# The order of work around the four routings, and the banks of two small results

### What does this kernel compute?

```python
x = x + attention(_layernorm(x))           # heads 8, depth 3, 4 circuits
x = x + ffn(_layernorm(x))

def _entangle(state, gates):               # three times, for q and for k
    new = ctrl * rot + (1.0 - ctrl) * s2   # ctrl = |s1|**2
    ...
pattern = einsum('bsid,bsjd->bsij', conj(qa), ka)
scores = abs(mod) ** 2 * SCALING
amps = sqrt(softmax(scores) + 1e-12)
weighted = einsum('bsij,bsjd->bsid', w, vq)
amp = clip(abs(weighted * coh), 1e-6, 1.0) # and the sign: the kernel's amplitudes
final = sum over circuits of sup_w[c] * corrected
out = real(final) @ W_out.T + b_out

def _route(x, gate_w, gate_bias):
    scores = sigmoid(x @ gate_w.T)
    group_scores = sum of the top 2 of each of 8 groups (scores + gate_bias)
    4 best groups, then the 8 best experts inside them (top_k)
    weights = 2.5 * scores / sum(scores)
expert_out = (silu(x @ gw.T) * (x @ uw.T)) @ dw.T   # for the experts picked
```

### What does the change do?

The counts of chunk 0 go into the free part of bank 7, where its ranks are; the pattern of the last chunk goes into bank 3, with a wait on its q state in place of one on an amplitude. In the stage with w == 1 `groups` goes ahead of `norms`, and the places of chunk 0 ahead of the entangling. Behind the stages the places of chunks 1 and 2 go ahead of amplitudes, the routing of chunk 2 ahead of all amplitudes of chunk 3, and for the last chunk logits, sigmoid, scores and groups go ahead of the first expert step's product. `sums_back` of the last chunk is split around a transposition.

```diff
--- before.py
+++ after.py
@@ -735,8 +735,11 @@
         def places_bank(m):
             return 7 if m == 0 else 5
 
-        def counts_bank(m):
-            return 0 if m == 0 else 4
+        def counts_of(m):
+            return bank[7][:, S * NE:(S + 1) * NE] if m == 0 else bank[4][:, 0:NE]
+
+        def pattern_bank(b):
+            return 3 if b == NCHUNK - 1 else 6
 
         def logits_bank(r):
             return 5 if r == NCHUNK - 2 else 1
@@ -1231,8 +1234,11 @@
                 old, tiles = m % 2, slice(m * S, (m + 1) * S)
                 bk, mine = bank[places_bank(m)], sel[:, m % 2 * S:(m % 2 + 1) * S, :].bitcast(F32)
                 rank_ps = bk[:, 0:S * NE].rearrange("p (i e) -> p i e", i=S)
-                here, counts = pos[:, tiles, :], bank[counts_bank(m)][:, 0:NE]
-                dve.wait_ge(count_ps, m + 1)
+                here, counts = pos[:, tiles, :], counts_of(m)
+                if m == 0:
+                    dve.wait_ge(place_ps, 1)
+                else:
+                    dve.wait_ge(count_ps, m + 1)
                 if old:
                     v.scalar_tensor_tensor(out=filled[:, 1, :], in0=counts, scalar=1.0 / P,
                                            in1=filled[:, 0, :], op0=ALU.mult, op1=ALU.add).then_inc(count_ready, 1)
@@ -1388,14 +1394,17 @@
                 project(f)
                 if f + 1 < NCHUNK:
                     moments(f + 1, st, mv, rt, var1)
+                if w == 1:
+                    groups()
                 norms(f)
                 encode(f)
                 if w == 1:
-                    groups()
                     experts_picked(0)
                 if w is not None:
                     amplitudes(w, 2)
                     amplitudes(w, 3)
+                if w == 1:
+                    places(0)
                 if f + 1 < NCHUNK:
                     one_over_deviation(f + 1, rt, std, rstd, std1)
                     sign_values(f)
@@ -1405,8 +1414,6 @@
                 entangle(f, 0, "k")
                 pattern_less_max(b)
                 controls(f, 1)
-                if w == 1:
-                    places(0)
                 entangle(f, 1)
                 if w == 1:
                     controls(f, 2)
@@ -1460,9 +1467,9 @@
 
             groups()
             experts_picked(NCHUNK - 3)
+            places(1)
             for k in range(4):
                 amplitudes(NCHUNK - 2, k)
-            places(1)
             owners(0)
             pattern_square(NCHUNK - 1)
             pattern_max(NCHUNK - 1)
@@ -1474,27 +1481,27 @@
             normalise(NCHUNK - 2)
             probabilities(NCHUNK - 1)
             scores(NCHUNK - 2)
+            groups()
+            experts_picked(NCHUNK - 2)
             amplitudes(NCHUNK - 1, 0)
             amplitudes(NCHUNK - 1, 1)
-            groups()
+            places(2)
             amplitudes(NCHUNK - 1, 2)
             amplitudes(NCHUNK - 1, 3)
-            experts_picked(NCHUNK - 2)
-            places(2)
             residual(NCHUNK - 1)
             moments(NCHUNK - 1, st2, mv2, rt2, var2)
             normalise(NCHUNK - 1)
             hidden, other_tiles = tiles_vector(dve)
+            scores(NCHUNK - 1)
+            groups()
             hidden(0, 0)
-            scores(NCHUNK - 1)
+            experts_picked(NCHUNK - 1)
             hidden(1, 1)
-            groups()
+            slots(3)
             hidden(2, 0)
-            experts_picked(NCHUNK - 1)
+            rows_of_slots(3)
             hidden(3, 1)
-            slots(3)
             hidden(4, 0)
-            rows_of_slots(3)
             hidden(5, 1)
             owners(1)
             tile_columns(1)
@@ -1555,7 +1562,7 @@
 
             def pattern_squares(b):
                 act.wait_ge(pat_ps, b + 1)
-                a_.activation(psq[:, :, :, :].rearrange("p n v h -> p (n v h)"), bank[6][:, :], ACT.Square)\
+                a_.activation(psq[:, :, :, :].rearrange("p n v h -> p (n v h)"), bank[pattern_bank(b)][:, :], ACT.Square)\
                     .then_inc(psq_ready, 1)
 
             def exponentials(b):
@@ -1597,9 +1604,12 @@
                     magnitudes(w, 2)
                     magnitudes(w, 3)
                 norms(f)
+                if w == 1:
+                    pattern_squares(b)
                 encoded(f)
                 gains(f, 0)
-                pattern_squares(b)
+                if w != 1:
+                    pattern_squares(b)
                 if w is not None:
                     measured(w)
                 state_squares(f, 1)
@@ -1659,8 +1669,8 @@
             exponentials(NCHUNK - 1)
             deviation(NCHUNK - 2, rt2, stdb, var2, std2)
             transposed(NCHUNK - 2, xn2T, bank[5], xn2T_ps, xn2T_ready)
+            sigmoid(NCHUNK - 2)
             amplitudes(NCHUNK - 1)
-            sigmoid(NCHUNK - 2)
             for k in range(4):
                 magnitudes(NCHUNK - 1, k)
             measured(NCHUNK - 1)
@@ -1668,8 +1678,8 @@
             first_tiles, second_tiles, other_tiles = tiles_scalar(act)
             transposed(NCHUNK - 1, xn2T, bank[4], xn2T_ps, xn2T_ready)
             first_tiles()
+            sigmoid(NCHUNK - 1)
             second_tiles()
-            sigmoid(NCHUNK - 1)
             other_tiles()
 
         @block.tensor
@@ -1746,11 +1756,13 @@
                 if half == 0:
                     pe.wait_ge(k_loaded, b * 64 + 64)
                     pe.wait_ge(q_loaded, b * 64 + 64)
-                    if has_before(b):
+                    if b == NCHUNK - 1:
+                        pe.wait_ge(state_ready["q"], NCHUNK * 6)
+                    elif has_before(b):
                         pe.wait_ge(amp_ready, b * 4 - 3)
                 for n in range(half * P // 2, (half + 1) * P // 2):
                     n4, n1 = 2 * (n // 64) + n % 2, n % 64 // 2
-                    ins = t.matmul(bank[6][32 * n4:32 * n4 + 32, n1 * 16:n1 * 16 + 16],
+                    ins = t.matmul(bank[pattern_bank(b)][32 * n4:32 * n4 + 32, n1 * 16:n1 * 16 + 16],
                                    kbd[:, :, :, n].rearrange("p s h -> p s h"), qs[:, :, :, n],
                                    start=True, stop=True)
                 if half:
@@ -1778,8 +1790,6 @@
                 pe.wait_ge(ex_ready, b * 4 + 4)
                 if has_before(b):
                     pe.wait_ge(mix_ready, b)
-                if b == 2:
-                    pe.wait_ge(place_ready, 1)
                 for g in range(4):
                     for a in range(2):
                         ins = t.matmul(bank[7][32 * g:32 * g + 32, 0:P], pair_sum[:, 16 - 16 * a:48 - 16 * a],
@@ -1787,14 +1797,16 @@
                                        start=a == 0, stop=a == 1)
                 ins.then_inc(z_sum, 1)
 
-            def sums_back(b):
-                pe.wait_ge(rz_ready, b + 1)
-                if has_before(b):
-                    pe.wait_ge(x1_ready, b)
-                for g in range(8):
+            def sums_back(b, part=range(8)):
+                if part[0] == 0:
+                    pe.wait_ge(rz_ready, b + 1)
+                    if has_before(b):
+                        pe.wait_ge(x1_ready, b)
+                for g in part:
                     ins = t.matmul(bank[g // 4][:, g % 4 * P:(g % 4 + 1) * P], pair_back[:, g, :], rz[:, :],
                                    start=True, stop=True)
-                ins.then_inc(rz_ps, 1)
+                if part[-1] == 7:
+                    ins.then_inc(rz_ps, 1)
 
             def weigh(b, r):
 
@@ -1816,6 +1828,8 @@
 
                 if not has_before(b):
                     pe.wait_ge(tables_ready, 1)
+                if b == 1:
+                    pe.wait_ge(place_ready, 1)
                 for k, (m, _) in enumerate(QUARTERS):
                     pe.wait_ge(amp_ready, b * 4 + max(k, 1) + 1)
                     ins = t.matmul(bank[7][32 * m:32 * m + 32, :], circ_sum[:, :], amp[:, m, :],
@@ -1847,7 +1861,7 @@
                 bk = bank[places_bank(m)]
                 if m == 0:
                     pe.wait_ge(tri_ready, 1)
-                    pe.wait_ge(mix_ready, 2)
+                    pe.wait_ge(amp_ready, 6)
                 elif m == 1:
                     pe.wait_ge(state_ready["k"], NCHUNK * 6)
                 else:
@@ -1855,8 +1869,7 @@
                 pe.wait_ge(sel_ready, m + 1)
                 mine = sel[:, m % 2 * S:(m % 2 + 1) * S, :]
                 for i in range(S):
-                    ins = t.matmul(bank[counts_bank(m)][:, 0:NE], ones_r[:, :], mine[:, i, :], start=i == 0,
-                                   stop=i == S - 1)
+                    ins = t.matmul(counts_of(m), ones_r[:, :], mine[:, i, :], start=i == 0, stop=i == S - 1)
                 ins.then_inc(count_ps, 1)
                 t.matmul(bk[:, 0:S * NE], upper_r[:, :], mine.rearrange("p i e -> p (i e)"), start=True, stop=False)
                 for i in range(S - 1):
@@ -1888,10 +1901,13 @@
                     encode(f)
```

(14 more changed lines are left out.)

### What did one profiled run look like?

How to read it: one execution, slowest core, us unless ns; L and a number is a source line. 1 busy time by engine, 2 the same in 40 slices (tenths; PEclk the granted TensorE clock), 3 DMA queues, 4 the chain that set the end, 5 groups by cost and what they waited for, 6 DMA issues and landing times.

```text
span 531.3 us, 12132 instructions
## 1 busy us (share of the span) xinstructions
PE 430.2 (81%) x3688; PEld 350.7 (66%) x3689; DVE 364.2 (69%) x1008; ACT 270.4 (51%) x483; POOL 304.3 (57%) x364
## 2 busy tenths in 40 slices
PE   5494898999988894947438689999999999999930
PEld 2242845874676354837137679999999999997520
DVE  5887255686689898964954935888666666666742
ACT  5882466458635662024115457777656566663200
POOL 8830220023120077777777777877777775777774
PEclk9699589859975898667657989999999999999975
DMA  8239939858892149489582546767777776754142
GB/s 199 48 129 221 257 123 295 109 177 309 229 273 15 41 127 231 88 224 332 170 257 83 156 149 221 232 209 236 217 227 230 226 229 211 228 174 153 43 113 55
DMA packets 107996, 96.20 MB, mean 181 GB/s; under 512 B 34482, under 2 KB 82866, under 8 KB 107954
## 3 DMA queue, kind: packets, MB, share of 16 engines
q1 hardware_dynamic: 94290, 61.95, 43.7%
q0 software_dynamic: 12800, 33.57, 19.2%
q10 hardware_dynamic: 864, 0.14, 0.2%
HBM read 44.25 MB, written 51.38 MB: 180 GB/s over the span
## 4 chain that ended last, share of the span: by engine, by line
PE 55%; DVE 23%; DMA 9%; ACT 7%; issue 4%; SPq 1%; POOL 1%; POOLq 0%; DVEq 0%
PE bank L646 14%; PE bank L666 10%; PE bank L627 5%; PE bank L657 5%; PE bank L1753 4%; DMA yin<-y_rows 2%; PE bank L1733 2%; DMA vbd<-slot_rows,rows 2%; PE bank L1811 2%; DMA y_rows<-mix 1%; PE bank L1821 1%; DVE x L543 1%; DMA kbd<-k_strips 1%; DVE wall L1105 1%; PE bank L1795 1%
## 5 line engine op out<-in xcount | busy, mean ns | idle before, releaser
L99 POOL DMA_INDIRECT slot_rows<-xn,rows x128 | 130.9, 1023 | 70.1 <-issue 38.1
L427 POOL DMA_INDIRECT vbd<-slot_rows,rows x128 | 127.7, 997 | 43.9 <-issue 30.8
L646 PE MATMUL bank<-wall,amp 128*128 x512 | 90.9, 322 | 7.1 <-DVE sh_hid L512 4.3
L646 PEld LDWEIGHTS bank<-wall,amp 128*128 128x128 f32 x512 | 79.5, 196 | 8.5 <-issue 8.3
L924 POOL DMA_DIRECT2D slot_rows<-pos x32 | 17.4, 561 | 91.2 <-ACT wall L1530 56.9
L512 DVE TENSOR_TENSOR sh_hid<-ex,bank 128x176 f32<-128x176 f32 x128 | 42.5, 336 | 37.6 <-ACT ex L447 30.8
L666 PE MATMUL bank<-wall,amp 88*128 x512 | 67.7, 275 | 0.5 <-DVE qs L518 0.5
L666 PEld LDWEIGHTS bank<-wall,amp 88*128 88x128 f32 x512 | 62.4, 192 | 1.3 <-issue 1.2
L438 ACT ACTIVATE amp<-bank 128x512 f32<-128x512 f32 x64 | 38.1, 596 | 32.8 <-PE bank L627 32.8
L447 ACT ACTIVATE ex<-bank 128x176 f32<-128x176 f32 x128 | 40.5, 317 | 24.0 <-PE bank L646 22.8
L1753 PEld LDWEIGHTS bank<-qs,kbd 128*32 128x32 f32 x1024 | 47.0, 208 | 8.4 <-DMA kbd<-k_strips 5.4
(11 more groups left out here) (273 smaller groups left out, 711.4 us busy)
## 6 DMA issues: line engine op xcount, KB each, us to landing
slot_rows<-pos POOLq DMA_DIRECT2D x32, 512.0 KB, 5.7
kbd<-slot_rows SPq DMA_DIRECT2D x64, 256.0 KB
slot_rows<-qs SPq DMA_DIRECT2D x64, 256.0 KB
wall<-in_wpack SPq DMA_DIRECT2D x22, 256.0 KB
q_strips<-wall SPq DMA_DIRECT2D x16, 256.0 KB
qs<-q_strips SPq DMA_DIRECT2D x16, 256.0 KB
k_strips<-wall SPq DMA_DIRECT2D x8, 256.0 KB, 3.5
kbd<-k_strips SPq DMA_DIRECT2D x16, 128.0 KB, 6.5
```

The costliest lines, as they stand in the source:

```text
L99: g.indirect_dma_start(out=slots_d[m // 2][:, :], out_offset=at_k, in_=xn2[:, i, :], in_offset=None)\
L427: nc.gpsimd.indirect_dma_start(out=back[:, m % BACK, :], out_offset=None, in_=slots_d[q // 2][:, :], in_offset=at_k).then_inc(back_in[m % ...
L646: ins = t.matmul(bank[bk + n // 2][:, n % 2 * 2 * NI:(n % 2 + 1) * 2 * NI], slot_xT[:, r4 % 2, n * P:(n + 1) * P], up_cols[:, :, bass.ds(a ...
```

### What were the times without the change?

| | us |
|---|---|
| median of three runs (530.83 to 531.69) | 531.34 |
| span of the profiled execution | 531.3 |
| TensorE matmul busy (81% of the span) | 430.2 |
| VectorE busy (69%) | 364.2 |
| GpSimd busy (57%) | 304.3 |
| ScalarE busy (51%) | 270.4 |
| TensorE busy in 320 to 340, of 20.00 | 20.00 |
| VectorE busy in 180 to 220, of 40.00 | 36.79 |

### Faster or slower?

The kernel now needs 2.0% more time.

The changed kernel takes 542.44 us (median of six runs, 540.91 to 544.38) against 531.36 us beside it: 1.0205 times as long, 95% interval 1.0174 to 1.0237. It is slower, by some 11 us where 3.7 were forecast, and 542.44 lies above the forecast range (529.0 to 539.5). The interval is clear of 1, but it leaves open whether the loss is more or less than 2%.

A forecast was written before the change was run, and what follows sets the result against it. Bound: a serial walk between VectorE's routing, TensorE's short steps and memory round trips, until expert steps run back to back. Terms 3 - 1.6 + 5 - 2 made about 4, taken as 3.7: 535.0 us, range 529.0 to 539.5.

The forecast's parts named there:

- the last routing: Last chunk: logits and groups run early yet hold back the first expert steps, which go one by one; minus 2 us.
- the circuit sum of chunk 2: Chunk 2: the sum waits for amplitudes behind chunk 1's places, ending some 3 us later, and the next round trip too.
- the split: Before chunk 3's weighing: splitting the sums' way back hides half of the 3.30 us wait at 239.20; minus 1.6 us.
- That the end follows the start of the back-to-back expert steps: Whole kernel: the end follows the start of the expert steps, from which TensorE is full; no size of its own.
- an early first scatter buys little: GpSimd: starting the first scatter earlier alone buys little, as it still waits 4.46 us on the expert steps' pace.
- The start of chunk 2's weighing: Middle stage: chunk 0's places fill idle VectorE time, but TensorE's second entangling step starts behind them; counted as nothing.
- The circuit sum of chunk 3: Chunk 3: the sum stands behind the rest of a routing and a set of places, partly paid by a head start; plus 5.
- The strongest way to the other side: Last routing gains more, amplitudes hide in waits, steps begin up to 4 us sooner, GpSimd's wait used up: 527.5 us; faster 0.25.

### Why the prediction went the right way and fell short

The main cause: in two places amplitudes were put behind routing work on VectorE, and the circuit sum, with the round trip through memory and all that follows, waits for them. With both sets of amplitudes put back in front and the rest of the change kept, the kernel took 530.5 us, 0.9978 times before (0.995 to 1.0005), where the changed kernel took 542.44 us, 1.0205 times. Alone, putting back those of chunk 2 gave 535.9 us, and those of chunk 3 538.58 us.

The forecast named this cause, but its terms, 3 - 1.6 + 5 - 2, make 4.4 us, of which it took 3.7. The same terms, read from the traces up to the start of the back-to-back expert steps, make 11.48. Three of them failed by 2 to 3 us each: the last routing, the circuit sum of chunk 2 and the split.

- **That the end follows the start of the back-to-back expert steps, and that an early first scatter buys little:** right. The scatters began 10 us earlier (174.62 instead of 184.70) and then waited for rows; a late gather moved from 447.76 to 457.33 with the steps. In the kernel with both amplitudes first the scatters still began at 176.03, and the time was that of before.
- **The start of chunk 2's weighing, counted as nothing:** 0.51 us late, which is within the scatter of single executions.
- **The circuit sum of chunk 2 ends some 3 us later:** the mechanism was right, the size failed. The time from the start of the weighing to the end of the sum grew by 5.27 us. The amplitudes ended at 225.6 instead of 218.4, 7.1 us later, which is nearly the whole set of places put ahead of them: from its first instruction on VectorE to the last that writes the rows it took 7.7 us (213.07 to 220.78) and had taken 8.1 before. The forecast charged 3 of these and gave no reason for leaving out the rest. Only 1.1 us of slack was there: before, the sum began that much behind the last amplitude (219.54), as TensorE was still in the pattern's first half.
- **Splitting the sums' way back, the products that hand the reciprocals of the softmax's sums back to VectorE, minus 1.6:** the split did save this, 7.44 to 5.89 us between two marks on VectorE. But the same change put ScalarE's sigmoid ahead of the square root that the weighing needs, with a table load of 1.28 us on each side of the sigmoid, and the time from the end of the probabilities to the weighing grew from 1.28 to 2.44 us. The forecast overlooked the root; in the kernel with both sets of amplitudes first, putting the root back in front as well brought this time from 2.36 to 1.28 us. The round trip through memory took 7.98 us instead of 7.46, and the way from the output to the reciprocal of the sums 6.40 instead of 5.97, since the sums themselves ran at the lower clock (1.11 us at 0.50 of full speed, 0.67 at 1.00 before). The net was plus 0.57. The Trainium skill's page "ScalarE: Activation LUTs", in its section "What ACT_TABLE_LOAD costs", says that every switch to a different set of functions costs a table load of about 1.28 us and a drain, some 2.66 us in all. The trace agrees with the load, 1.28 us, but not with the drain: the root began 0.02 us behind the load, so the load alone is what counts here.
- **The circuit sum of chunk 3, plus 5:** right, in mechanism and in size, 4.49 us.
- **The last routing, minus 2:** this term was the furthest off. From the end of the last circuit sum to the transposition of the tile rows, where the back-to-back steps begin, it took 47.19 us, 0.64 more than before. Logits ran early, but `groups` now stood on VectorE ahead of the first step's work there, and TensorE sat idle for 6.20 us before the second step's products. With this part undone the kernel took 543.27 us, 1.0203 times before (1.0151 to 1.0256): no gain shows either way. (With the amplitudes of chunk 3 first and this part kept, the same way took 45.53 to 46.34 us against 46.55 before, so it may win up to 1 us there.) That the early work and the wait cancel is read from the trace and was not taken apart by a run.

Added up, the measured terms are 0.51 + 5.27 + 0.57 + 4.49 + 0.64 = 11.48 us. Some 1.9 us came back in the first back-to-back step, which ran at full clock, so the two profiled executions differ by 9.5. The strongest way to the other side named, a gain through GpSimd's early start, did not come about: its wait for the steps stayed.

### What carries over to other kernels?

An engine that is idle part of the time still puts a chain in order: before moving a block ahead of another on it, ask which of the two something else is waiting for, and charge the whole block to that chain unless the trace shows it getting shorter. Feeding a queue of transfers earlier won nothing here, as a later stage set its last part. Where two ScalarE functions that need different tables change places, look at which of them the chain waits for, and count the table loads in front of it.

### What was not expected of the hardware?

The first back-to-back expert step met TensorE's lower clock in the kernel before (0.50 of full speed in 311 to 313, the 1.2 GHz level) and full speed in the changed one (1.00 in 322 to 325), though the work is the same; its products took 2.71 and 1.46 us. In both, TensorE had just gone through short waits around the tile rows (0.74, 0.59 and 0.40 us before; 0.60, 0.59 and 0.15 with the change). Of the kernels with parts put back, the one with the amplitudes of chunk 3 first met the lower clock at this step too (2.62 us), and the other four did not (1.46 us). These traces do not show what decides it.

In the changed kernel the lower clock had fallen on earlier steps, among the last routing: while TensorE sat idle from 293.20 to 299.40 the granted clock went from 0.98 (292 to 294) to 0.50 (296 to 298), and it was 0.50 again in 310 to 312. About 1.9 us of the 11.48 came back between the transposition of the tile rows and the shared blocks, 1.7 of them in this first step from its products on, and the rest in a shorter wait ahead of them.
